# One graph transformer kernel: five edits at the two ends of an eight-head attention

### Which function is being tuned?

```python
def gqa(x, wq, wk, wv, wo, n_kv):
    ...
    scores = jnp.einsum('bhqd,bhkd->bhqk', q, k) / jnp.sqrt(jnp.float32(D_K))
    attn = jax.nn.softmax(scores, axis=-1)
    out = jnp.einsum('bhqk,bhkd->bhqd', attn, v)
    out = out.transpose(0, 2, 1, 3).reshape(B, S, D_MODEL)
    return out @ wo
routing_input = x.mean(axis=1)
logits = jax.nn.relu(routing_input @ r_w1 + r_b1) @ r_w2 + r_b2
sel = jnp.argmax(jax.nn.softmax(logits, axis=-1), axis=-1)
```

### What does the change do?

Five edits:
- The choice of the weight set is found by a maximum and an index search over eight numbers in place of six small operations, and GpSimd begins the low parts of the rows only when the choice is made.
- The key weights are split quarter by quarter, and the first two blocks of the key product run the high-high pass, the low-row pass and the low-weight pass in that order, each quarter as it is there.
- The keys of head 1 are loaded ahead of the output weights and rounded inside the value stage.
- For heads 1 to 7 and query tiles 3 to 9, the maximum pass contracts 64 rows (high queries with high keys) where it contracted 128 (high and low queries), and its three column chunks use the lower, upper and lower half of the rows. For that the query's high part and the low keys lie in the half of rows that they have in the queries, with the row of the maximum in the other half, and GpSimd clears the rest.
- The first output tile is computed before the last sums, the second to sixth behind them without a wait for the last round's normalised heads, and the rest after it.

```diff
-            load("qm", QM[h % 2][0:DK].bitcast(F32), QS[64 * (h % 2):64 * (h % 2) + 64, h].bitcast(F32))
-            if h == 0:
+            if h == 1:
                 sp.wait_ge(rows_full, ROW["ffn_v"] + TILES)
                 load_chosen("woa", WOA)
...
+            load("qm", QM[h % 2][OWN[h % 2]].bitcast(F32), QS[64 * (h % 2):64 * (h % 2) + 64, h].bitcast(F32))
...
+            pool.wait_ge(sel_ready, 1)
             for c in range(C):
                 pool.wait_ge(xl_hi, c + 1)
...
             for t in range(TILES):
                 act.wait_ge(rows_full, ROW["ffn_v"] + t + 1)
                 act.activation(VA[:, t], row_psum(ROW["ffn_v"] + t)[0:TOK, :], ACT.Copy).then_inc(rows_free, 1)
+                if t == 6:
+                    key_highs(1)
...
             max_row(0)
-            act.wait_ge(rows_full, ROW["ffn_v"] + TILES)
-            key_highs(1)
...
-            pe.wait_ge(xl_lo, C)
-            pe.wait_ge(proj_lo, 1)
-            split_stage("ffn_k", 4, WK_PARTS, XLT_PARTS, C)
+            k_out = [open_col(COL["ffn_k"] + m) for m in range(2)]
+            for i, (w_part, x_part) in enumerate(((0, 0), (0, 1))):
+                for c in range(C):
+                    if i == 0:
+                        pe.wait_ge(xl_hi, c + 1)
+                        pe.wait_ge(proj_hi, c + 1)
+                    else:
+                        pe.wait_ge(xl_lo, c + 1)
+                    for m in range(2):
+                        for lo, hi in CHUNKS:
+                            pe.matmul(k_out[m][:, lo:hi], WK_PARTS[w_part][:, c, ch(m)], XLT_PARTS[x_part][:, c, lo:hi],
+                                      start=i == 0 and c == 0, stop=False)
+            pe.wait_ge(proj_lo, C)
...
+                if h and t >= MAX_HALVES:
+                    if t == MAX_HALVES:
+                        pe.wait_ge(loads["qm"], 16 * (h + 1))
+                    by_half = [None, None]
+                    by_half[h % 2], by_half[1 - h % 2] = QS[:, h], QM[h % 2]
+                    for (lo, hi), half in zip(CHUNKS, (LOW, HIGH, LOW)):
+                        q = by_half[half.start // DK]
+                        ins = pe.matmul(max_bank[:, lo:hi], q[half, tok(t)], KHH[h % 3][half, lo:hi], start=True, stop=True)
...
+            pe.wait_ge(att_ready, 2 * (HEADS * len(ROUNDS) - 1))
+            attention_out(0, 1)
             key_sums(HEADS * len(ROUNDS) - 1)
-            pe.wait_ge(loads["woa"], 16)
+            attention_out(1, ROUNDS[-1][0] // TOK)
             pe.wait_ge(att_ready, 2 * HEADS * len(ROUNDS))
-            row_stage("ffn_o", TILES, lambda c, t: ATT[:, c, tok(t)], lambda c, t: WOA[:, c], C)
+            attention_out(ROUNDS[-1][0] // TOK, TILES)
...
+            done(dve.memset(small[0:1, 12:20], -3.0e38))
...
-            done(dve.tensor_tensor(small[0:1, 15:16], l1, l2, ALU.max))
-            done(dve.tensor_tensor(small[0:1, 16:17], small[0:1, 15:16], l0, ALU.is_gt))
-            done(dve.tensor_tensor(small[0:1, 17:18], l2, l1, ALU.is_gt))
-            done(dve.tensor_scalar(small[0:1, 18:19], small[0:1, 17:18], 1.0, None, ALU.add))
-            done(dve.tensor_tensor(small[0:1, 19:20], small[0:1, 16:17], small[0:1, 18:19], ALU.mult))
-            dve.tensor_copy(sel_i[:], small[0:1, 19:20]).then_inc(sel_ready, 1)
+            top = small[0:1, 20:28]
+            done(dve.max(top, small[0:1, 12:20]))
+            dve.max_index(sel_i[:].bitcast(U32), top, small[0:1, 12:20]).then_inc(sel_ready, 1)
...
-            dve.tensor_tensor(WK_PARTS[1], WK, WK_PARTS[0].bitcast(F32), ALU.subtract).then_inc(proj_lo, 1)
+            for c in range(C):
+                dve.wait_ge(proj_hi, c + 1)
+                dve.tensor_tensor(WK_PARTS[1][:, c], WK[:, c], WK_PARTS[0][:, c].bitcast(F32), ALU.subtract).then_inc(proj_lo, 1)
```

More of the change, by code:

```diff
@@ L96 @@
 P_RING = 9
+MAX_HALVES = 3
 ADDS = TILES - 1
@@ L183, in build @@
         small = sb("small", [128, 32])
-        sel_i = sb("sel_i", [1, 1], I32)
+        sel_i = sb("sel_i", [1, 8], I32)
         bn_st = sb("bn_st", [128, 8, 3, 6])
@@ L295, in build @@
         KHH = [part_r(8, C * D, N), part_r(8, C * D + N, N), part_r(4, 0, N)]
-        KLO = [part_r(3, i * N, N, DK + 1) for i in range(2)]
-        QM = [part_r(3, (2 + i) * N, N, DK + 1) for i in range(2)]
+        KLO = [part_r(3, i * N, N) for i in range(2)]
+        QM = [part_r(3, (2 + i) * N, N) for i in range(2)]
+        LOW, HIGH = slice(0, DK), slice(DK, 2 * DK)
+        OWN, MAX_ROW, BIAS_ROWS = (HIGH, LOW), (0, DK), (slice(0, 2 * DK), slice(0, DK + 1))
         VA = rows(7)
@@ L485, in _ @@
                          k_dram[64 * (h % 2):64 * (h % 2) + 64, (h // 2) * N:(h // 2) * N + N])
+                if h == 1:
+                    sp.wait_ge(rows_full, ROW["ffn_v"] + TILES)
+                    load_chosen("woa", WOA)
                 sp.wait_ge(q_hi, h + 1)
@@ L488, in _ @@
                     sp.wait_ge(ring_full, step_entry(STEPS * (h - 1)) + 1)
-                load("qm", QM[h % 2][0:DK].bitcast(F32), QS[64 * (h % 2):64 * (h % 2) + 64, h].bitcast(F32))
-                if h == 0:
-                    sp.wait_ge(rows_full, ROW["ffn_v"] + TILES)
-                    load_chosen("woa", WOA)
+                load("qm", QM[h % 2][OWN[h % 2]].bitcast(F32), QS[64 * (h % 2):64 * (h % 2) + 64, h].bitcast(F32))
             sp.wait_ge(av_step, HEADS * STEPS)
@@ L657, in split_keys @@
                     pool.wait_ge(ring_full, step_entry(STEPS * (h - 1) - 1) + 1)
-                pool.tensor_tensor(KLO[h % 2][0:DK], KD[0:DK], KHH[h % 3][0:DK].bitcast(F32),
+                own = OWN[h % 2]
+                pool.tensor_tensor(KLO[h % 2][own], KD[own], KHH[h % 3][own].bitcast(F32),
                                    ALU.subtract).then_inc(k_split, 1)
             pool.wait_ge(k_stored, 16)
+            done(pool.memset(KLO[0][LOW].bitcast(F32), 0.0))
+            done(pool.memset(QM[0][LOW].bitcast(F32), 0.0))
             for i in range(2):
-                pool.memset(KLO[i][DK:DK + 1].bitcast(F32), 1.0).then_inc(k_ones, 1)
+                pool.memset(KLO[i][MAX_ROW[i]:MAX_ROW[i] + 1].bitcast(F32), 1.0).then_inc(k_ones, 1)
             split_keys(0)
@@ L677, in _ @@
                 if at == 4 and h + 1 < HEADS:
+                    pool.wait_ge(sum_added, adds_done(s))
                     split_keys(h + 1)
+                    pool.wait_ge(k_split, h + 2)
             pool.wait_ge(av_step, HEADS * STEPS)
@@ L855, in _ @@
             act.wait_ge(loads["wk"], 16)
-            act.activation(WK_PARTS[0], WK, ACT.Copy).then_inc(proj_hi, 1)
+            for c in range(C):
+                act.activation(WK_PARTS[0][:, c], WK[:, c], ACT.Copy).then_inc(proj_hi, 1)
             act.wait_ge(loads["wq"], 16)
@@ L881, in _ @@
                 act.activation(VA[:, t], row_psum(ROW["ffn_v"] + t)[0:TOK, :], ACT.Copy).then_inc(rows_free, 1)
+                if t == 6:
+                    key_highs(1)
             def max_row(h):
-                row = QM[h % 2][DK:DK + 1].rearrange("p (t n) -> p t n", n=TOK)
+                at = MAX_ROW[h % 2]
+                row = QM[h % 2][at:at + 1].rearrange("p (t n) -> p t n", n=TOK)
                 for i, (lo, hi) in enumerate(GROUPS):
@@ L890, in max_row @@
                                    ACT.Copy).then_inc(ring_done, 1)
+            act.wait_ge(k_ones, 2)
             max_row(0)
-            act.wait_ge(rows_full, ROW["ffn_v"] + TILES)
-            key_highs(1)
             for s in range(HEADS * STEPS):
@@ L1191, in _ @@
             pe.matmul(o[0:1, 0:3], small[:, 5:6], r_w2[:], start=True, stop=True).then_inc(rows_full, 1)
-            pe.wait_ge(xl_lo, C)
-            pe.wait_ge(proj_lo, 1)
-            split_stage("ffn_k", 4, WK_PARTS, XLT_PARTS, C)
-            pe.wait_ge(proj_lo, 2)
+            k_out = [open_col(COL["ffn_k"] + m) for m in range(2)]
[11 more added lines that the diff above has]
+            pe.wait_ge(proj_lo, C)
+            for m in range(2):
+                for lo, hi in CHUNKS:
+                    for c in range(C):
+                        ins = pe.matmul(k_out[m][:, lo:hi], WK_PARTS[1][:, c, ch(m)], XLT_PARTS[0][:, c, lo:hi],
+                                        start=False, stop=c == C - 1)
+                ins.then_inc(cols_full, 1)
+            for m in range(2, 4):
+                split_block("ffn_k", m, WK_PARTS, XLT_PARTS, C)
+            pe.wait_ge(proj_lo, C + 1)
             split_stage("ffn_q", 4, WQ_PARTS, XLT_PARTS, C)
-            pe.wait_ge(proj_lo, 3)
+            pe.wait_ge(proj_lo, C + 2)
             def max_scores(h, t):
@@ L1208, in max_scores @@
                     pe.wait_ge(k_hi, h + 1)
-                for lo, hi in CHUNKS:
-                    ins = pe.matmul(max_bank[:, lo:hi], QS[:, h, tok(t)], KHH[h % 3][:, lo:hi], start=True, stop=True)
+                if h and t >= MAX_HALVES:
[6 more added lines that the diff above has]
```

(40 more changed lines are left out.)

### What does the profiler show before the change?

One profiled execution on the slowest core, in us unless ns is written; L12 is line 12 of the kernel. 1 busy time (PEld: TensorE's weight loads), 2 busy tenths in 40 slices (PEclk: granted clock), 3 DMA queues, 4 the chain that ended last, 5 costly groups with the idle time before them and its releaser, 6 DMA issues.

```text
span 1666.7 us, 18532 instructions
## 1 busy us (share of the span) xinstructions
PE 1468.8 (88%) x7115; PEld 978.5 (59%) x7115; DVE 682.8 (41%) x1240; ACT 371.1 (22%) x609; POOL 460.1 (28%) x447
## 2 busy tenths in 40 slices
PE   5999978999988489799999988999999719998986
PEld 3546745544557367577777734678866616654543
DVE  6422056789325714366666331424252461110100
ACT  2210003212020223244444405202152101100010
POOL 3100021004210301288788818102010022331111
PEclk9999998999989689899999999999999659999999
DMA  6000010005000021211111073003002925999995
GB/s 201 0 0 0 1 53 1 26 1 193 6 0 0 10 103 55 63 25 24 25 32 24 1 163 85 1 0 127 1 1 114 379 96 206 398 388 406 412 409 195
DMA packets 41611, 176.15 MB, mean 106 GB/s; under 512 B 6231, under 2 KB 6817, under 8 KB 39604
## 3 DMA queue, kind: packets, MB, share of 16 engines
q1 hardware_dynamic: 37499, 169.23, 28.1%
q0 software_dynamic: 3712, 5.40, 1.5%
q10 hardware_dynamic: 313, 0.35, 0.1%
HBM read 153.35 MB, written 19.05 MB: 103 GB/s over the span
## 4 chain that ended last, share of the span: by engine, by line
PE 75%; DVE 8%; DMA 6%; SPq 4%; POOL 3%; issue 2%; ACT 2%; POOLq 0%; DVEq 0%; ACTq 0%
PE psum L996 9%; PE psum L987 6%; PE psum L1018 6%; PE psum L1251 5%; PE psum L1472 5%; PE psum L1153 5%; PE psum L1452 4%; PE psum L1010 4%; PE psum L1239 3%; SPq L422 3%; PE psum L1210 3%; PE psum L1330 3%; DMA arena<-in_w_down 2%; PE psum L1240 2%; PE psum L1142 2%
## 5 line engine op out<-in xcount | busy, mean ns | idle before, releaser
L676 POOL TENSOR_TENSOR arena<-arena 125x420 f32<-125x420 f32 x192 | 178.5, 930 | 27.3 <-ACT arena L901 0.7
L1472 PE MATMUL psum<-arena 128*39 128x512 f32 (+1 forms) x704 | 158.5, 607 | 12.5 <-DMA arena<-in_w_down 9.6
L1766 DVE TENSOR_REDUCE neg_max<-psum 125x1 fp32r<-125x1250 f32 x80 | 116.7, 1459 | 113.0 <-PE psum L1210 113.0
L901 ACT ACTIVATE arena<-psum 125x420 f32<-125x420 f32 x240 | 107.8, 521 | 130.7 <-PE psum L1240 130.7
L1472 PEld LDWEIGHTS psum<-arena 128*39 128x39 f32 (+1 forms) x704 | 51.5, 117 | 113.5 <-issue 108.7
L1018 PE MATMUL psum<-arena 128*125 128x512 f32 (+3 forms) x344 | 108.3, 475 | 4.1 <-issue 2.4
L987 PE MATMUL psum<-arena 128*128 128x512 f32 (+1 forms) x288 | 105.1, 527 | 1.3 <-ACT arena L782 0.7
L1251 PE MATMUL psum<-arena 125*64 125x210 f32 x960 | 102.7, 349 | 0.0
L758 POOL DMA_INDIRECT out_x<-arena,idx x32 | 44.8, 1400 | 206.8 <-DMA out_x<-arena,idx 119.9
L1452 PEld LDWEIGHTS psum<-arena 128*128 128x128 f32 (+1 forms) x704 | 95.6, 191 | 8.2 <-issue 5.7
L1452 PE MATMUL psum<-arena 128*128 128x156 f32 (+1 forms) x704 | 97.7, 302 | 2.3 <-DVE arena L1993 1.6
(11 more groups left out here) (358 smaller groups left out, 2355.6 us busy)
## 6 DMA issues: line engine op xcount, KB each, us to landing
arena<-in_w_down SPq DMA_DIRECT2D x96, 768.0 KB, 19.8
arena<-in_w_up SPq DMA_DIRECT2D x32, 682.5 KB, 17.5
arena<-in_w_down SPq DMA_DIRECT2D x32, 512.0 KB
a_spill<-arena SPq DMA_DIRECT2D x1, 5468.8 KB
adj<-a_spill SPq DMA_DIRECT2D x1, 5468.8 KB
bc<-k_dram SPq DMA_DIRECT2D x16, 312.5 KB, 4.5
gw<-in_gw SPq DMA_DIRECT2D x2, 2048.0 KB, 8.7
arena<-in_wkqv SPq DMA_DIRECT2D x1, 3072.0 KB, 20.1
```

Source lines behind the costliest of these rows:

```text
L676: pool.tensor_tensor(SUMS[rnd % 2], SUMS[rnd % 2], PT[s % P_RING], ALU.add).then_inc(sum_added, 1)
L1472: ins = pe.matmul(o[64 * j:64 * j + CAP, :], ACTT[g % 2][0:w, f, at:at + CAP], DN[e % 5][0:w, f], start=f == 0, stop=f == FT - 1)
L1766: dve.tensor_reduce(neg_max[:, k:k + 1], max_bank[:, 0:N], AX.X, ALU.max, negate=True).then_inc(max_ready, 1)
```

### How long did it take before?

| what | us |
|---|---|
| median of three runs | 1669.67 |
| the profiled execution, its own time | 1668.56 |
| its span in the profile | 1666.7 |
| TensorE busy in the span | 1468.8 (88%) |
| VectorE, GpSimd, ScalarE busy | 682.8, 460.1, 371.1 |
| from the router's last product to the first key product (TensorE) | 570.81 to 590.81 |
| first score of head 0 to the end of the last weighing | 695.78 to 958.67 |
| distance of two batches with a maximum pass, and without one | 3.14 and 2.56 |
| wait of the next weight load behind each batch of half-width value products | 0.31 |

### What did the forecast say?

TensorE was taken to bound the attention, so cuts to its standstills and column count count: 12.5 us (choice and keys), 8 (head 1's keys), 7.5 (output rows) and 5 (halved pass) add to 33 us, giving 1637 us, range 1628 to 1648.

### Did it help?

Faster: a run takes 1.7% less time than it did.

| | before | after |
|---|---|---|
| median, us | 1669.57 (1668.67 to 1671.43, 4 runs) | 1640.26 (1636.73 to 1642.0, 4 runs) |
| span of the profiled execution, us | 1666.7 | 1638.5 |
| mean granted TensorE clock | 0.94 | 0.947 |

The ratio is 0.983 with a 95% interval of 0.9811 to 0.9848: 29.3 us by the medians. The two traces, 28.2 us apart and cut at the same instructions, say where they come from. Each number is the distance between the starts that the row names.

The account below looks back on a forecast made before the run.

Parts of the forecast that it names:

- choice and keys: Before the key products: choice ends near 571.7 instead of 580.4, keys start near 578.2 instead of 590.81; gain 12.5 us.
- output rows: Around the attention's last sums: two output tiles fill TensorE's standstills of 4.03 and 2.44 us; gain 7.5 us.
- head 1's keys: Ahead of the first scores: early keys leave only the maximum rows and an exponential table load; gain 8 us.
- the halved pass: Maximum pass in the head loop: two products side by side, 0.1 us counted for each of 49 passes; gain 5 us.
- Nothing behind the attention holds TensorE to a fixed moment: Stages after the attention: no fixed moment there holds TensorE, so the gains add to 33 us.
- The side on which the kernel would have got slower: Head loop: halves in turn, two 0.31 us re-divisions each, sums stalled 2 us a head; 1683 us, slower 0.03.

### Why was the prediction nearly right, and where it missed?

The forecast was 1637 us in a range of 1628 to 1648, as a sum of four gains, 33 us; measured were 1640.26 us, 29.3 us less than before. The stages that the edits touch got 30.2 us shorter by the traces. Two of the four terms fit what was measured (choice and keys, output rows), one was a little large (head 1's keys), one was over twice too large (the halved pass). A gain of 1.8 us that no term foresaw made up for part of that, so some of the closeness is luck.

**The main cause: the choice of the weight set, held up by GpSimd.** The forecast expected the keys 12.5 us earlier, by a choice without VectorE operations that run beside GpSimd's subtractions, and by key weights taken quarter by quarter. Measured were 12.6 us: 9.0 are the choice (9.9 to 0.9 us) and 3.6 the quarters (4.33 to 0.78 us from the rounding to the first product). With both halves of the choice's edit undone (six small operations in place of two searches, and GpSimd not held back), the small operations took up to 2.74 us again and the kernel 1647.52 us, against 1637.98 with them; the first score came 8.0 us later behind the router. With the six operations kept and GpSimd merely held back, each took at most 0.15 us and the kernel 1635.3 us; with the searches and no hold, the searches took 0.16 and 0.15 us beside GpSimd and the kernel 1637.93 us. So either half alone is enough, which the forecast, crediting them together, did not see. The Trainium skill, "GPSIMD Engine Reference", section Specifications, says that GpSimd shares its buffer interfaces with VectorE, with contention for VectorE's instructions that read two inputs there. The traces agree: two-input operations of one element took 0.90 to 2.74 us, one-input ones at most 0.16.

**Head 1's keys: forecast 8 us, measured 6.8.** The forecast took away TensorE's wait for head 1's rounded keys, which ended at this row of the kernel before:

```profile
694.61 1.38 PE L1210 MATMUL psum<-arena_r 128*125 128x512 f32 x3 [8.12 <-ACT arena_r L867]
```

The wait is gone, and 0.68 us of standstill ahead of the first score are left. From the first key product to the first score it is 6.8 us shorter. In that stretch the 288 key and query products took 58.2 us, where they had taken 57.0, so the rest of it gave 8.0. The 1.2 us went to the clock, here before and then after (stretch and its length, busy us and instructions of TensorE, its weight loads, VectorE, ScalarE and GpSimd, then the granted clock, the share of the DMA engines and GB/s):

```profile
590.80:594.00 3.20, 3.19 (x8) 2.56 (x9) 2.43 (x2) 0.08 (x1) 0.00 (x0) 0.56 0.00 0
594.00:600.00 6.00, 6.00 (x33) 5.11 (x32) 0.00 (x0) 0.74 (x1) 0.00 (x0) 1.00 0.00 0
```

```profile
580.55:587.55 7.00, 7.00 (x24) 5.82 (x25) 7.00 (x5) 3.33 (x4) 5.04 (x2) 0.63 0.47 198
587.55:600.00 12.45, 12.45 (x64) 10.46 (x63) 2.13 (x2) 2.43 (x2) 0.00 (x0) 1.00 0.00 0
```

Behind a standstill of 7.4 us the first 7.0 us of products had a granted clock of 0.63 on average, where behind one of 20.0 us it had been 0.56 over only 3.2 us. The forecast left this loss out. It also left out a gain at the other end. Before, TensorE had stood 8.1 us ahead of the first scores and ran them at the lower of its two levels (1.2 GHz); now it is busy nearly up to them and starts at the upper one (2.4 GHz), as the same view shows before and then after:

```profile
694.60:699.40 4.80, 4.79 (x14) 4.25 (x15) 1.68 (x2) 2.73 (x4) 1.22 (x2) 0.50 0.31 67
699.40:705.00 5.60, 5.40 (x34) 3.93 (x34) 2.97 (x3) 2.69 (x6) 5.29 (x5) 1.00 0.01 3
```

```profile
678.00:684.00 6.00, 4.93 (x31) 3.74 (x30) 3.82 (x3) 4.40 (x9) 2.91 (x3) 1.00 0.57 190
```

The loop of all heads got 4.0 us shorter. With the whole maximum pass put back it was still 1.8 us shorter than before, so 2.2 belong to the halved pass. Of the 1.8 us, 1.4 are there when the second batch of scores begins, which is this start; the last 0.4 build up slowly over the eight heads, and no run shows their cause.

**Output rows: forecast 7.5 us, measured 7.8.** The forecast let output tiles fill TensorE's two standstills around the last sums, 4.03 and 2.44 us. One tile stands in the wait for GpSimd's last sums and leaves 0.40 us of it, and nine follow without a gap; the 80 products took 34.9 us in place of 36.1.

**The halved maximum pass was mis-sized: forecast 5 us, measured 2.2.** The forecast took 0.2 us off each of 49 passes, for two products side by side in the two halves of TensorE's rows, and gave half of that back for dividing the array anew. With the whole pass put back alone the stretch from the first score to the last weighing grew from 258.5 to 260.7 us, 0.045 us a pass. The two products do begin together, and the halves do save time inside the pass (0.53 us to the next weighing, in place of 0.67). But the first half-height product comes 0.27 us behind the last score product, and its weights are loaded only then; at full height the load begins beside the last score product, and the product follows after 0.19. So a pass saves 0.14 us, not 0.2, and pays 0.08 of it at its entry. The Trainium skill, "TensorEngine Tiling (Array Packing)", section Tiling Modes, says that changing the tiling mode drains the engine. The trace agrees: ahead of the halved products of all 49 passes TensorE stood idle, 13.9 us in all, without a wait that the profile shows.

**"Nothing behind the attention holds TensorE to a fixed moment" was wrong.** The forecast added its gains up on that ground. The next stage's 1 MB of input weights is issued when the attention is complete, behind 6.1 MB of adjacency counts, and landed 38.7 us later. Before, TensorE came to it later than that; with the output rows done earlier it waited 1.8 us, and of the 7.8 us gained 1.0 was gone at that product. Issued ahead of the counts, the load landed after 8.6 us and the wait vanished. The whole time, 1637.05 against 1637.98 us, does not tell the two apart.

The side on which the kernel would have got slower, halves in turn with two re-divisions and 2 us of stalled sums a head, did not come about: a head took 33.3 us in place of 33.65.

### What carries over to other kernels?

A one-element operation on VectorE that took over 2 us beside a GpSimd operation was no slow operation: holding GpSimd back for that moment, or a form with one input, brought it to 0.15 us, and one of the two was enough. Before shortening a stage, look at which transfers are issued at its end and how long they take to land: a gain larger than that slack runs into them. A narrower pass between others of a different shape is worth what it saves less the change of shape, here 0.14 us less 0.08.

### What did the hardware show that was not expected?

- VectorE's two-input operations are not only slowed by GpSimd's but seem to wait for them: single elements took 2.74, 2.74 and 2.56 us beside splits of 2.79 us, and each ended as a split ended. A two-input operation with one input in PSUM took 0.15 us in the same moment.
- The contention goes both ways a little. VectorE's low parts of the first two key quarters took 2.41 and 3.36 us beside GpSimd's splits, those of the other two 0.68 us when GpSimd had ended. GpSimd's last split, which began while VectorE was at the first quarter, took 3.32 us in place of 2.85 at most, and its four 11.69 us in place of 11.19.
- A 1 MB load landed 38.7 us after its issue behind 6.1 MB, and 8.6 us after it ahead of them.
